# A fused attention and mixture-of-experts layer on 8 cores: seven weights cast straight into SBUF, smaller DMA descriptors, two PSUM pairs for the shared steps

**Trace summary.** The page is one execution under the profiler, slowest core; times in us unless marked ns, Lnnn a source line. Parts: engine busy times, 40 slices in busy tenths (PEclk is TensorE's granted clock), DMA queues, the critical chain, the costliest instruction groups (busy, mean ns, idle before and its releaser), DMA issues.

```text
span 1112.5 us, 19326 instructions; the slowest of 8 cores (1095.5 to 1112.5 us)
## 1 busy us (share of the span) xinstructions
PE 846.2 (76%) x5783; PEld 451.4 (41%) x5783; DVE 445.8 (40%) x956; ACT 365.1 (33%) x602; POOL 332.6 (30%) x450
## 2 busy tenths in 40 slices
PE   1974787887878677854885369769599799987696
PEld 1542454544545454531442124334244344443242
DVE  1212554565666565552552033622133223322153
ACT  0242344455554434552421013101122122212165
POOL 3011123223222232241210001112367466634333
PEclk9987898899999888866988669889699899998799
DMA  9997666874888678549999936979988987897787
GB/s 162 168 161 130 130 145 129 181 151 123 169 153 184 151 182 183 137 127 164 167 144 134 125 95 119 238 261 296 243 132 135 201 131 123 134 206 109 136 283 251
DMA packets 66245, 183.35 MB, mean 165 GB/s; under 512 B 13732, under 2 KB 27684, under 8 KB 61156
## 3 DMA queue, kind: packets, MB, share of 16 engines
q0 software_dynamic: 25264, 74.98, 49.5%
q1 hardware_dynamic: 40884, 107.13, 31.6%
HBM read 160.51 MB, written 91.05 MB: 226 GB/s over the span
## 4 chain that ended last, share of the span: by engine, by line
PE 42%; DMA 30%; DVE 8%; issue 8%; ACT 6%; SPq 2%; POOL 2%; DVEq 0%; ACTq 0%; POOLq 0%
DMA x1dram<-yh,toks 13%; PE ps L1020 9%; DMA hsdram<-hsb 7%; PE ps L695 6%; PE ps L684 5%; PE ps L707 4%; PE ps L1110 4%; PE ps L887 3%; PE ps L879 3%; DVE bden L1260 3%; DMA awdram<-prb 2%; DMA SU<-Su 2%; ACT sw L1690 2%; DMA WK<-Wk 2%; DMA scdram<-sw 2%
## 5 line engine op out<-in xcount | busy, mean ns | idle before, releaser
L2091 POOL DMA_INDIRECT x1dram<-yh,toks x78 | 121.7, 1560 | 121.8 <-DMA x1dram<-yh,toks 92.3
L1020 PE MATMUL ps<-wall,xgT 128*128 x624 | 150.0, 384 | 0.1
L1020 PE MATMUL ps<-wall,hTt 128*128 x312 | 82.0, 410 | 38.6 <-DVE yh L1573 23.6
L1983 POOL TENSOR_SCALAR ust<-ust 128x1 f32<-128x1 f32 x16 | 4.5, 281 | 276.3 <-DVE ust L1295 276.3
L879 PE MATMUL ps<-XT,SG 128*128 128x512 bf16 x256 | 69.9, 422 | 19.4 <-DMA SU<-Su 14.8
L887 PE MATMUL ps<-XT,SU 128*128 128x512 bf16 x256 | 64.6, 398 | 25.1 <-DVE hsb L1324 24.6
L684 PE MATMUL ps<-XT,WQ 128*128 128x448 bf16 (+1 forms) x320 | 70.9, 373 | 16.3 <-DMA WK<-Wk 16.3
L1690 ACT COPY sw<-ps 112x512 f32<-112x512 f32 (+1 forms) x76 | 77.0, 1120 | 19.0 <-DMA scdram<-sw 9.7
L1020 PEld LDWEIGHTS ps<-wall,xgT 128*128 128x128 bf16 x624 | 58.9, 99 | 58.0 <-issue 3.9
L1830 ACT ACTIVATE yh<-ps,probs 128x512 f32<-128x512 f32 x39 | 26.8, 688 | 158.5 <-PE ps L1020 92.3
L695 PE MATMUL ps<-WV,XT 128*128 128x512 bf16 x304 | 78.0, 405 | 0.0
(11 more groups left out here) (231 smaller groups left out, 1469.7 us busy)
## 6 DMA issues: line engine op xcount, KB each, us to landing
scdram<-sw SPq DMA_DIRECT2D x36, 448.0 KB, 8.2
wall<-wgbdram SPq DMA_DIRECT2D x7, 2048.0 KB
xr<-x SPq DMA_DIRECT2D x16, 512.0 KB, 7.4
x1dram<-xr SPq DMA_DIRECT2D x16, 512.0 KB, 6.7
wdbdram<-Wd POOLq DMA_DIRECT2D x8, 1024.0 KB, 28.9
wall<-wdbdram SPq DMA_DIRECT2D x8, 1024.0 KB, 21.6
xs<-x1dram SPq DMA_DIRECT2D x16, 512.0 KB, 5.9
out<-xs SPq DMA_DIRECT2D x16, 512.0 KB, 4.4
```

The source lines that it names most:

```text
L1020: ins = pe.matmul(out, lhsT, w.bitcast(BF16), start=first, stop=last)
L2091: q.indirect_dma_start(out=half_rows, out_offset=bass.IndirectOffsetOnAxis(ap=toks[z][:, t:t + 1], axis=0), in_=yh[2 * (t % 2) + z][:], in ...
```

**Timings so far.**

| what | value |
|---|---|
| three runs | 1107.7, 1110.48, 1151.65 us; median 1110.48 |
| profiled execution, its own time | 1114.04 us |
| span of its slowest core (core 5) | 1112.5 us; all cores 1095.5 to 1112.5 |
| PE, DVE, ACT, POOL busy | 76%, 40%, 33%, 30% of the span |
| mean granted TensorE clock, core 5 | 0.887 |
| DMA queue q0 (POOL's) | 74.98 MB, 49.5% of the 16 DMA engines' span |
| DMA queue q1 (SP's) | 107.13 MB, 31.6% |
| HBM | 160.51 MB read, 91.05 MB written, 226 GB/s |

**Reference program.**

```python
q = ln(silu(x @ Wq)); k = ln(silu(x @ Wkv[:, :E])); v = silu(x @ Wkv[:, E:])
wp = silu(x @ Wwin + bwin)               # per head: width and sharpness of a soft mask
attn = softmax(scores(q, k, 17 keys) * SCALE - (1 - soft_mask(wp)) * 10000)
x1 = layernorm(x + silu((attn @ v) @ Wout))
rw = softmax(top_k(x1 @ Wr + expert_bias, 2))
eo = (silu(x1 @ Wg[e]) * (x1 @ Wu[e])) @ Wd[e]            # for each expert e
y  = sum(rw * eo) + (silu(x1 @ Sg) * (x1 @ Su)) @ Sd      # Sg, Su, Sd: shared expert
out = layernorm(x1 + y)
```

**Change tried.**

1. `precast` keeps gate and up of experts 4 to 7 (steps 6 to 13), `precast_down` the down weights of experts 3 to 7 (now steps 14 to 18). The gate-up weights of experts 1 to 3, the down weights of experts 0 to 2, and Sd are cast by POOL straight into SBUF: experts 1 to 3 in step 25, down 0 and 1 in step 26, down 2 after attention, Sd in four pieces at tiles 18, 20, 22 and 24. The attention buffers are laid out anew so that these places are free by then.
2. All these casts and SP's weight loads get `max_dma_last_dim` = 4096, which cuts a copy's rows into descriptors of at most 4096 bytes. Wv, Wout and x^T keep theirs.
3. `SG` and `SU` share one tensor, and the shared steps wait for them in four parts rather than two.
4. The last eight shared steps alternate between pP and (pST, pA). `table` comes two shared steps earlier, `experts_of_tiles` three later.
5. SP stores hidden tiles 24 to 28 before any weight load; expert 4's gate-up, down 5 and down 6 go between the last stores.
6. The load for tile 16 waits for `p_gu` 16 and goes to another place; `hs` comes back in four parts, at `p_gu` 34 to 37. The waits for the last hidden stores move from the first Silu to the first writes of `yh`.

```diff
-TAB = 6
+TAB = 4
+SHARED = [(tb, f) for tb in range(4) for f in range(8)]
...
-DPOS = [163648, 171840, 139072, 196416, 204608, 81728, 73536, 163648]
-HSPOS, SDPOS, XPOS, SQPOS, STPOS = 89920, 147264, 122688, 180032, 196416
+DPOS = [163648, 171840, 139072, 196416, 204608, 81728, 73536, 147264]
+HSPOS, SDPOS, XPOS, SQPOS, STPOS = 89920, 155456, 122688, 180032, 196416
...
-    wgb_dram = nc.dram_tensor("wgbdram", [7, 128, 8192], BF16, kind="Internal").ap()
-    wdb_dram = nc.dram_tensor("wdbdram", [NEXP, 128, 4096], BF16,
+    wgb_dram = nc.dram_tensor("wgbdram", [4, 128, 8192], BF16, kind="Internal").ap()
+    wdb_dram = nc.dram_tensor("wdbdram", [5, 128, 4096], BF16,
...
+        SGU = sb("SGU", [128, 16384], BF16, sh)
...
             def load_gate_up(e):
                 at = (GPOS[e] - LOW) // 2
                 sp.dma_start(out=wall[:, at:at + 8192],
-                             in_=wgb_dram[e - 1]).then_inc(m_e[e], 32)
+                             in_=wgb_dram[e - 4],
+                             max_dma_last_dim=ROWB).then_inc(m_e[e], 32)
 
             def load_down(e):
                 at = (DPOS[e] - LOW) // 2
                 sp.dma_start(out=wall[:, at:at + 4096],
-                             in_=wdb_dram[e]).then_inc(m_d[e], 16)
-
-
-            attention_left(sp)
-            sp.wait_ge(m_pre, 16 * 14)
-            load_gate_up(1)
-            sp.wait_ge(m_pred, 16 * NEXP)
-            for e in (0, 1):
-                load_down(e)
-            load_gate_up(2)
-            load_down(2)
-            load_gate_up(3)
-            for k in range(NFILL, 32):
+                             in_=wdb_dram[e - 3],
+                             max_dma_last_dim=ROWB).then_inc(m_d[e], 16)
+
+            for k in range(NFILL, 29):
                 store_hidden(k)
 
+            sp.wait_ge(p_shu, 28)
+            sp.wait_ge(m_pre, 16 * 8)
+            load_gate_up(4)
+            store_hidden(29)
+            sp.wait_ge(p_rank, 3)
+            sp.wait_ge(m_pred, 16 * 5)
+            load_down(5)
+            store_hidden(30)
+            load_down(6)
+            store_hidden(31)
+
             sp.wait_ge(p_shu, 32)
-            sp.wait_ge(v_tab, 2)
             load_down(3)
-            load_gate_up(4)
+            load_gate_up(5)
             load_down(4)
-            load_gate_up(5)
-            load_down(5)
             load_gate_up(6)
-            load_down(6)
+            sp.wait_ge(v_tab, 3)
+            sp.wait_ge(v_route, 1)
             load_gate_up(7)
+
+            sp.wait_ge(p_gu, 16)
+            load_down(7)
+
+            def load_hidden(tb):
+                sp.dma_start(out=view(hs, 512 * tb, [[TOK, 8], [1, 512]]),
+                             in_=bass.AP(hs_dram.tensor, 512 * tb,
+                                         [[8 * TOK, 128], [TOK, 8], [1, 512]])
+                             ).then_inc(m_hl[tb], 16)
+
             for j in range(6):
                 sp.wait_ge(m_hs[j], 16 * len(range(j, 32, 6)))
-            sp.wait_ge(m_pres, 32)
-
-            sp.wait_ge(p_gu, 16)
-            sp.dma_start(out=SD[:], in_=sdb_dram).then_inc(m_sd, 16)
-
-            sp.wait_ge(p_dn, 16)
-            load_down(7)
-
-            sp.wait_ge(p_gu, 34)
-            sp.dma_start(out=hs[:], in_=hs_dram).then_inc(m_hl, 16)
+            for tb in range(4):
+                sp.wait_ge(p_gu, 34 + tb)
+                load_hidden(tb)
...
-                    pe.wait_ge(m_sg[f // 4], 64)
+                tb, f = SHARED[k]
+                ahead = k >= NFILL and k % 2 == 0
+                g, u = pP if ahead else (pST, pA)
+                at = 8192 * (f // 4) + 1024 * (f % 4)
+                if k < 8 and f % 2 == 0:
+                    pe.wait_ge(m_wqk[f // 2], 64)
                 if f == 0:
                     pe.wait_ge(a_xt, 8 * tb + 7)
                 if k == 0:
                     pe.wait_ge(v_stp, 5)
                     pe.wait_ge(a_wp, NAT)
+                elif k == NFILL:
+                    pe.wait_ge(a_P, NP)
+                elif k > NFILL:
+                    pe.wait_ge(a_shs, k - 1)
                 else:
                     pe.wait_ge(a_shs, k)
                 for c in range(8):
-                    ins = pe.matmul(g[:], SG[:, 1024 * f + 128 * c:
-                                             1024 * f + 128 * c + 128],
+                    ins = pe.matmul(g[:], SGU[:, at + 128 * c:at + 128 * c + 128],
                                     xt(c, 512 * tb, 512), start=c == 0, stop=c == 7)
                 ins.then_inc(p_shg, 1)
-                if k:
+                if k > NFILL:
+                    pe.wait_ge(v_shh, k - 1)
+                elif k:
                     pe.wait_ge(v_shh, k)
-                pe.wait_ge(v_A, max(n_router, A_USE[("m", 39)] + 1))
+                if not ahead:
+                    pe.wait_ge(v_A, max(n_router, A_USE[("m", 39)] + 1))
                 for c in range(8):
-                    ins = pe.matmul(u[:], SU[:, 1024 * f + 128 * c:
-                                             1024 * f + 128 * c + 128],
+                    ins = pe.matmul(u[:], SGU[:, at + 4096 + 128 * c:
+                                              at + 4096 + 128 * c + 128],
                                     xt(c, 512 * tb, 512), start=c == 0, stop=c == 7)
                 ins.then_inc(p_shu, 1)
...
             def gate(t):
-                if t < NEXP:
+                if t < 7:
                     pe.wait_ge(m_e[t], 32)
+                elif t == 16:
+                    pe.wait_ge(m_e[7], 32)
                 pe.wait_ge(v_xg, t + 1)
                 if t == 0:
-                    pe.wait_ge(a_P, NP)
+                    pe.wait_ge(a_shs, 31)
+                    pe.wait_ge(v_shh, 31)
...
-                    pe.wait_ge(m_sd, 16)
-                    pe.wait_ge(m_hl, 16)
+                    pe.wait_ge(m_sd, 64)
+                if m % 4 == 0:
+                    pe.wait_ge(m_hl[m // 4], HL_BASE[m // 4] + 16)
...
-                if k == NFILL + 3:
-                    experts_of_tiles()
                 if k == NFILL + TAB:
                     table()
+                if k == NFILL + TAB + 2:
+                    experts_of_tiles()
...
+                else:
+                    for j in ((0, 1), (2, 3, 4))[t]:
+                        v.wait_ge(m_hs[j], 16 * len(range(j, 32, 6)))
...
-                else:
-                    for j in range(6):
-                        a.wait_ge(m_hs[j], 16 * len(range(j, 32, 6)))
...
-                            in_=src[:, 2048 * j:2048 * j + 2048]).then_inc(done, 16)
+                            in_=src[:, 2048 * j:2048 * j + 2048],
+                            max_dma_last_dim=ROWB).then_inc(done, 16)
...
-                            in_=(Wg_h, Wu_h)[z][e + 1]).then_inc(m_pre, 16)
+                            in_=(Wg_h, Wu_h)[z][e + 4],
+                            max_dma_last_dim=ROWB).then_inc(m_pre, 16)
 
             def precast_down(e):
-                q.dma_start(out=wdb_dram[e], in_=Wd_h[e]).then_inc(m_pred, 16)
-
-            def precast_shared(z):
-                q.dma_start(out=bass.AP(sdb_dram.tensor, 4096 * z,
-                                        [[8192, 128], [1, 4096]]),
-                            in_=bass.AP(Sd_h.tensor, 4096 * z,
-                                        [[8192, 128], [1, 4096]])
-                            ).then_inc(m_pres, 16)
+                q.dma_start(out=wdb_dram[e], in_=Wd_h[e + 3],
+                            max_dma_last_dim=ROWB).then_inc(m_pred, 16)
+
+            def load_down(e):
+                at = (DPOS[e] - LOW) // 2
+                q.dma_start(out=wall[:, at:at + 4096], in_=Wd_h[e],
+                            max_dma_last_dim=ROWB).then_inc(m_d[e], 16)
+
+            def load_shared_down(z):
+                q.dma_start(out=SD[:, 2048 * z:2048 * z + 2048],
+                            in_=Sd_h[:, 2048 * z:2048 * z + 2048],
+                            max_dma_last_dim=ROWB).then_inc(m_sd, 16)
+
+            def load_shared(z, j):
+                at = 8192 * (j // 2) + 4096 * z + 2048 * (j % 2)
+                q.dma_start(out=SGU[:, at:at + 2048],
+                            in_=(Sg_h, Su_h)[z][:, 2048 * j:2048 * j + 2048],
+                            max_dma_last_dim=ROWB).then_inc(m_wqk[j], 16)
 
             def load_expert(e):
                 at = (GPOS[e] - LOW) // 2
-                q.dma_start(out=wall[:, at:at + 4096], in_=Wg_h[e]).then_inc(m_e[e], 16)
+                q.dma_start(out=wall[:, at:at + 4096], in_=Wg_h[e],
+                            max_dma_last_dim=ROWB).then_inc(m_e[e], 16)
                 q.dma_start(out=wall[:, at + 4096:at + 8192],
-                            in_=Wu_h[e]).then_inc(m_e[e], 16)
+                            in_=Wu_h[e],
+                            max_dma_last_dim=ROWB).then_inc(m_e[e], 16)
...
-                if 6 <= s < 20:
+                if 6 <= s < 14:
                     precast(s - 6)
+                elif 14 <= s < 19:
```

(67 more changed lines are left out.)

7 lines of the change are left out of this document (removed).

**Estimate beforehand.** It took DMA to bound the kernel, near 9 tenths busy in slices 18 to 40, with PE waiting on transfers. Gains 8 + 37 - 4 + 8 - 6 + 9 = 52 us took 1114.0 to 1062, median-adjusted to 1059; range 1032 to 1090.

**Effect.** The edit saved 2.8% of the run time.

| | before | after |
|---|---|---|
| median of the runs timed together | 1109.84 us | 1080.54 us |
| the profiled execution's own time | 1114.04 us | 1081.21 us |
| span of its slowest core | 1112.5 (core 5) | 1079.7 (core 3) |
| ratio, with its 95% interval | | 0.9721, 0.9659 to 0.9783 |

The change makes the kernel 2.8% faster, 29 us by the medians and 33 us between the two profiled executions; I had forecast 52. The time lies in the range. Of the parts of the sum, the fewer waits in steps 20 to 26 (A and B) and the last down weight (D) came out near their size, C was small as forecast but with the other sign, E cost more than forecast, and F gained nothing. Some executions of every kernel run at a lower granted clock and take longer; ratios and intervals leave these out.

The account below looks back on a forecast made before the run.

Parts of the forecast that it names:

- A: Step 20's wait for SG and SU, split in four parts: first wait shorter, gain 8 us, between 0 and 11.
- B: Steps 21 to 26: casts within HBM leave and with them the long packets; gain 37 us, bounds 25 and 42.
- D: Last down weight, loaded earlier, at p_gu 16: its wait and the slow group behind it go; gain 8 us, bounds 5 and 9.
- C: From T0 to the weights' end, DMA time decides: 4 us lost, bounds -15 and +16; early tiles' excess of 25 us stays.
- E: Sd cast among the tiles, in front of chained scatter-adds: 6 us lost, bounds -14 and 0.
- F: Loading hs in four parts spreads one late scatter-add over four tiles: gain 9 us, bounds 3 and 13.
- T0: Start of shared step 24, the first after attention; 699.5 us in the kernel before, forecast near 655.
- Start: Early steps: precasts in steps 6 to 18 instead of 6 to 19 and new SBUF places cost nothing.
- 1: Rival: turns between queues stay long, SP's stores held up in steps 25 and 26; 10 us instead of 37, 1086; chance 0.15.
- 2: Rival: PE's shorter tail before the tiles shows, casts end early and gathers land at once; 1039; chance 0.15.
- 3: Rival: short packets are dear, casts before the first gather +56 us, Wq and Wk +24; slower, 1151; chance 0.06.
- 4: Rival: nothing much, another wait stands behind each stall (HBM shared with other cores); 1105; chance 0.09.

Follow-up runs that it names:

- before_cap: The kernel before with its casts and weight loads cut at 4096 bytes a descriptor, nothing moved; 1083.14 us, ratio 0.9822 to the kernel before.
- after_nocap: The kernel after with descriptors uncut (up to 64 KB); only two of five runs comparable, 1080.24 and 1084.11 us, no interval.
- e3_plain: The kernel after with expert 3's gate and up cast within HBM in steps 19 and 21 and loaded by SP; 1065.13 us, ratio 0.9644 to before.
- sd_plain: The kernel after with Sd cast within HBM in steps 21 and 22 and one plain load, no casts among the tiles; 1068.58 us, ratio 0.9682 to before.
- hs_rows: The kernel after with each of hs's four parts two whole feature blocks, 8 KB rows cut at 4 KB; 1070.25 us, ratio 0.9697 to before.
- hs_one: The kernel after with hs loaded in one piece at p_gu 34, as in the kernel before; 1071.12 us, ratio 0.9702 to before.

**Why the prediction was right and where it missed.**

**A, B (-45; measured -49.8).** T0 came at 653.9 us, 654.5 by the sum. The mechanism of turns is shown: q0's packets take 0.22 us in 604 to 648 us after (296 us of engine time for 1340 packets; "near 0.2 us" was forecast, 9.1 GB/s per engine too), and no PE gap over 5 us is left in steps 21 to 26. From the queues of the kernel after in that stretch:

```profile
q0 software_dynamic: 1340, 2.68, 42.1%
```

By the medians of the cores the part is -41.8. The longest hidden store there takes 16.3 us, where the forecast had 15.

The missed step is whose gain it is. B said that the casts leave "and with them the long packets". before_cap and after_nocap show that cutting them in place does nearly the same.

That the turns are one packet long can be read from the kernel before itself, within the store of 46 us (606 to 642 us):

```profile
q0 software_dynamic: 160, 3.67, 93.8%
q1 hardware_dynamic: 160, 0.59, 5.2%
```

In its three thirds q0 has 49, 62 and 49 packets and q1 50, 61 and 49: one for one, some three of each on an engine in 12 us. In before_cap, 630 to 645 us, it is 695 against 677. The Trainium skill (DMA: Bandwidth & Descriptors, "Queues, rings and completion order") has an engine drain a whole packet, typically 9 to 17 descriptors, before it switches. The traces agree that it switches between packets, but show no such bundle of cast rows; here the measurement decides. With descriptors as the only edit of before_cap, packets went from 3.0 to 0.28 us and the gaps went with them.

**Start (forecast 0; measured +4.2).** "Cost nothing" for steps 1 to 19 missed by 4 us. One part is in step 15, which takes 3.4 us longer; PE's value matmuls there ran at half clock (3.45 us for eight, 1.75 elsewhere). This is no effect of the change: the step takes 30.1 us instead of 26.7 on two cores of the kernel before as well, on five of after and on three in its second profile, where step 20 is at 493 us. By the medians of the cores the start is 3.7 us later in one profile of after and 1.1 earlier in the other.

**C (forecast +4; measured -1.5).** Two errors that nearly cancel, so its small size is luck. The first tile came 8.2 us later, where part C left it at T0 + 52 and had only the end of the loads 8 us later (T0 + 87 against T0 + 79). e3_plain shows the casts in front of the gather to be its cause. What also missed is "it stays" for the excess of the first tiles. They take 9.7 us less: five intervals of 7.7 us each, where the kernel before had 9.7 and the pace without loads is 6.2.

**D (-8; measured -8.4).** As worked out: no wait for the last down weight.

**E (+6; measured +14.7, by the medians +11.6).** The term is mis-sized. The casts do stand in front of scatter-adds, at 3 to 6 us each, but I let 8 of their 14.4 us vanish in the 14% of DMA time left free by the tiles and in the buffers. That share is an average. The scatter-adds wait for one another, so a cast delays the chain by most of its length. sd_plain shows it, with 13 us back on the slowest core and 8 by the medians.

**F (-9; measured +9.5, and -3.1 behind it; by the medians +2.9 and -0.7).** The gain is missing, and two sentences failed. The first takes a scatter-add of 20.3 us instead of 5.2 for the cost of one load. It cost PE less: tiles 33 to 38 took 39.9 us before, 8 to 9 above five tiles at 6.2 to 6.3, so a gain of 9 would have needed all of it. Spread over four tiles the load costs as much as in one piece (hs_rows and hs_one), so the slack of 0.9 us a tile took up nothing, as in E. The second is "Its 4.2 MB take 13 us per engine either way": 15.7 us in 1 KB rows by the medians, 16.7 on the slowest core. The rest of the 49.4 us on the slowest core stays open.

By the Trainium skill's fixed 2 us on each DMA that GpSimd issues (DMA: Bandwidth & Descriptors, "Anatomy of one DMA — SWDGE (gpsimd) path"), taken for SP's too, the sum would have been an estimated 40 us, closer to the 33 measured. Yet hs_rows, with four DMAs, takes no longer in that stretch than hs_one with one (41.7 and 41.9 us by the medians), so no such cost shows in F.

On the slowest cores F is 15.4 us worse than forecast (+6.4 with what lies behind it, for -9), E 8.7, the start 4.2 and the stretches forecast at nothing 1.6; A and B are 4.8 us better, C 5.5, D 0.4. Together 19.2 us, the difference between 52 and 32.8: errors of both signs, so that the total came nearer than its parts. The rivals: 1 is out (before_cap); 2 did not happen, as the casts end near T0 + 55; 3 is out (0.22 us a packet; Wk's wait is 23.3 us against 20.8 in the chains of the slowest cores, and 21.0 in after_nocap, so 2 to 3 us where it wanted 10); 4 is out, as the gain in steps 20 to 26 shows.

**What to carry to other kernels.**

- Where small stores share the DMA engines with bulk copies, look at the time of one packet of the bulk queue first: each row of a store waited for one such packet. Cutting the copies' rows at 4096 bytes took packets from 3.0 to 0.28 us and 41 us out of steps 20 to 26 (205.1 less 163.9) with nothing moved.
- Nothing long belongs into a queue in front of a copy that the next work waits for: a gather behind 9 MB of casts was 21 us of idle PE, and four casts of 0.5 MB between chained scatter-adds cost most of their length (12 to 15 us of 14.4) although 14% of the DMA time was free.
- Cost two edits against the same stall together: each alone brought three quarters of it or more.
- Read a stretch on all cores before explaining it. The slowest core alone made 9.5 us of a loss that the median of the cores puts at 3.

**What the runs showed of the hardware that I had not expected.**

- A cast's engine time per byte hardly depended on its packets. Into SBUF it moved 9.1 GB/s per engine at 2 KB, 8.7 at 3.6 KB. Within HBM it was slower: 6.8, and in 560 to 660 us, with expert 0's cast into SBUF among them, 7.1 both before (14.6 KB a packet) and in before_cap (2.0 KB).
- Two busy queues got one packet each in turn, with long packets and with short ones: 160 against 160 in 36 us where q0's were long, 695 against 677 in 15 us where they were short.
- Beside the tiles a plain load of 4.19 MB from HBM took 13.6 us of every engine in rows of 4 KB (hs_rows), 13.3 in rows of 32 KB (66.4% of 20 us in the kernel before), but 15.7 in rows of 1 KB (after), each the median of the 8 cores.
